# A fused two-layer decoder on one core: rows turned in fp32 before their scale is known, the context's first values after them, fp6 weights in the middle of causal attention

**Profile.** One profiled execution on the slowest core, in us unless ns is written; L12 is line 12 of the kernel. 1 busy time (PEld: TensorE's weight loads), 2 busy tenths in 40 slices (PEclk: granted clock), 3 DMA queues, 4 the chain that ended last, 5 costly groups with the idle time before them and its releaser, 6 DMA issues.

```text
span 753.8 us, 21891 instructions
## 1 busy us (share of the span) xinstructions
PE 688.1 (91%) x8586; PEld 455.8 (60%) x8592; DVE 596.2 (79%) x1457; ACT 420.1 (56%) x888; POOL 308.6 (41%) x484
## 2 busy tenths in 40 slices
PE   4799999988999999778999998999999999999995
PEld 3355565555667665324666655676677777676673
DVE  7848999987899996687998755478888877778874
ACT  2356566533444444646878786555656565655640
POOL 5226666657445542503464412133323332233331
PEclk9979999999999999979999999999999999999998
DMA  9100000000000000321000000000000001000000
GB/s 278 64 1 3 3 2 3 2 2 2 3 2 2 3 2 2 115 85 58 3 3 3 2 3 2 16 15 18 19 20 19 18 18 31 24 20 19 18 5 11
DMA packets 13257, 17.39 MB, mean 23 GB/s; under 512 B 1698, under 2 KB 7778, under 8 KB 13028
## 3 DMA queue, kind: packets, MB, share of 16 engines
q1 hardware_dynamic: 13156, 15.99, 6.9%
HBM read 10.68 MB, written 5.31 MB: 21 GB/s over the span
## 4 chain that ended last, share of the span: by engine, by line
DVE 44%; PE 43%; issue 6%; ACT 3%; POOL 2%; DMA 1%; SPq 0%; DVEq 0%; ACTq 0%; POOLq 0%
PE sA L297 13%; PE OB L297 13%; PE M L297 10%; DVE mx L1561 6%; DVE big L1523 4%; DVE xn_all L1395 3%; DVE l L1725 3%; DVE rden L1487 3%; PE sB L297 2%; DVE lmx L1685 2%; DVE f L1379 2%; DVE stats L1391 2%; DVE mm_hl L1568 2%; PE M L699 2%; DVE fitr L1541 2%
## 5 line engine op out<-in xcount | busy, mean ns | idle before, releaser
L1186 POOL TENSOR_SCALAR rs<-mom 128x1 f32<-128x1 f32 (+1 forms) x100 | 19.4, 194 | 239.8 <-DVE mom L1392 233.7
L1561 DVE TENSOR_REDUCE mx<-sA 128x8 f32<-128x1024 f32 x64 | 78.1, 1220 | 16.8 <-PE sA L297 15.5
L929 ACT ACTIVATE probs<-sB 128x1024 f32<-128x1024 f32 x64 | 65.8, 1027 | 37.4 <-PE sB L297 36.4
L1321 POOL TENSOR_TENSOR big<-big,lr 128x512 f32<-128x512 f32 x48 | 50.4, 1077 | 63.9 <-ACT lr L1089 63.9
L297 PE MATMUL sA<-zz,qk 32*128 32x512 f32 x256 | 74.0, 649 | 0.2
L297 PE MATMUL sB<-zz,qk 32*128 32x512 f32 x256 | 74.0, 651 | 0.0
L1190 POOL TENSOR_TENSOR rs<-rs,halves 128x1 f32<-128x1 f32 (+1 forms) x100 | 57.6, 576 | 8.3
L297 PE MATMUL OB<-probs,vz 128*32 128x128 f32 x1536 | 51.9, 275 | 3.6 <-DVE oT L1491 2.5
L911 ACT ACTIVATE probs<-big 128x1024 f32<-128x1024 f32 x32 | 33.7, 1054 | 34.9 <-DVE big L1523 34.9
L297 PE MATMUL OB<-probs,izero 128*32 128x128 f32 x1536 | 51.1, 274 | 0.0
L1685 DVE TENSOR_REDUCE lmx<-sA 128x4 f32<-128x1024 f32 x32 | 38.7, 1210 | 15.0 <-PE sA L297 15.0
(11 more groups left out here) (302 smaller groups left out, 1861.9 us busy)
## 6 DMA issues: line engine op xcount, KB each, us to landing
ctx_v<-xnT SPq DMA_DIRECT2D x8, 260.0 KB, 2.1
ctx_v<-ghat SPq DMA_DIRECT2D x8, 260.0 KB, 2.0
xnT<-ctx_v SPq DMA_DIRECT2D x8, 260.0 KB, 2.8
ghat<-ctx_v SPq DMA_DIRECT2D x8, 260.0 KB, 2.8
x_res<-x_dram SPq DMA_DIRECT2D x4, 256.0 KB, 4.6
wide_sb<-wide_in_dram SPq DMA_DIRECT2D x1, 1024.0 KB, 5.8
out_dram<-x_res SPq DMA_DIRECT2D x16, 64.0 KB, 2.6
lwkv<-l_wkv_dram SPq DMA_DIRECT2D x1, 512.0 KB
```

The source lines that it names most:

```text
L929: a(half_of(probs_of(ph, c), u), sB[:, :].rearrange("p (h t) -> p h t", t=T), ACT.Exp, scale=SCALE)\
L1321: p.tensor_tensor(qkn[n % 2][:, k, :].rearrange("p (h e) -> p h e", e=LD), qkr[n % 2][:, k, :].rearrange("p (h e) -> p h e", e=LD), spanne ...
L1561: v.tensor_reduce(mx[hf][:, :], sA[:, :].rearrange("p (h t) -> p h t", t=T), AX.X, ALU.max)\
```

**Timings so far.**

| what | value |
|---|---|
| median of the timed runs | 748.71 us |
| the profiled execution's own time | 755.54 us |
| its span in the trace | 753.8 us |
| mean granted TensorE clock | 0.974 of full speed |
| busy share of the span: TensorE, VectorE, ScalarE, GpSimd | 91%, 79%, 56%, 41% |
| chain that ended last | VectorE 44%, TensorE 43%, issue 6% |
| hidden layer in the trace: scale known, first gate product, last group's maximum ends | 306.71, 311.04, 328.35 us |
| four fp32 128x128 transposes into one bank (of the context) | 0.66 us |
| four bf16 128x128 transposes into one bank (of the rows) | 0.39 us |
| ScalarE, 128x1024 fp32 | 1.02 us |
| the context's values 12, 13, 14 and 15 on TensorE | 2.08, 2.04, 1.92, 1.02 us |
| the ten-odd VectorE operations of the fp6 weights | 0.63, 1.62, 1.18 and 1.68 us in four parts, at 341.0, 348.4, 356.5 and 363.6 us |

**Computes.**

```python
x = x + L0_attn(layernorm(x))
x = x + L0_xattn(layernorm(x), ctx, ctx)          # "cross attention"
x = x + L0_ffn(layernorm(x))                      # "hidden layer"
x = x + L1_attn(layernorm(x))                     # "causal attention"
x = x + L1_xattn(ctx, layernorm(x), mask, ...)    # latent attention: keys and values of the context too
x = x + L1_ffn(layernorm(x))                      # both factors in blocks of fp6

def act_fake_quant(x, clip):                      # one scale for the whole tensor
    scale = sigmoid(clip) * max(abs(x)) / 127
    return clip_(round(x / scale), -128, 127) * scale

def L0_ffn(x):                                    # 128 -> 352 -> 128
    xq = act_fake_quant(x, clip_x)
    h = act_fake_quant(silu(xq @ quant(w_gate).T) * (xq @ quant(w_up).T), clip_down)
    return h @ quant(w_down).T
```

**Change tried.** The normalised rows of each group are turned in fp32, straight after cross attention, and evicted to a tile of their own (`xT32`); they are scaled and rounded afterwards into one bf16 tile for each group, so the transposes and evictions between quantising and the products go away. The four turns stand ahead of the context's values 1 to 4 on TensorE and on ScalarE, three of them before the maximum over the tensor and the fourth after it. The clearing of the last third of `hT` goes from GpSimd to ScalarE, behind the first value's eviction. The load of ScalarE's silu table goes ahead of the fourth eviction. At the start of causal attention TensorE gets three products that nobody reads in two places, the eviction of the second sequence's turned rows goes behind the first masked keys of the first, and quantising h of sequence 4 goes one step later on VectorE. The four parts of the fp6 weights go from steps -2 to 4 to steps 16 to 22.

```diff
@@ -159,9 +159,9 @@
...
         silu = [flat_l[:, i * 512:(i + 1) * 512] for i in range(CH)]
-        xq32 = flat_l[:, 1536:2048].rearrange("p (k d) -> p k d", k=4)
-        xqb = [flat_l[:, 2048 + i * 256:2304 + i * 256].bitcast(bf16).rearrange("p (k d) -> p k d", k=4) for i in range(2)]
-        xqT = flat_l[:, 2560:2816].bitcast(bf16)
+        xT32 = [big[:, CH, 512 * g:512 * (g + 1)] for g in range(G)]
+        xq32 = flat_l[:, 1536:2048]
+        xqT = [flat_l[:, i:i + 256].bitcast(bf16) for i in (2048, 2304, 2560, 3200)]
         hq = [flat_l[:, 2816 + i * 192:3008 + i * 192].bitcast(bf16).rearrange("p (c t) -> p c t", c=CH) for i in range(2)]
...
@@ -567,30 +567,40 @@
...
             def hidden_layer():
+                def turned_rows(g):
+                    pe_until.wait_ge("x_xn", 4 * g + 4)
+                    pe_until.wait_ge("b_xT", g - 1)
+                    for k in range(4):
+                        last = transpose(M[g % 2][:, k * T:(k + 1) * T], xn_all[:, 4 * g + k, :], ident[:, :])
+                    last.then_inc(s_("b_T"), 1)
+
+                pe_until.wait_ge("x_vz", B)
+                pe_until.wait_ge("x_rope", B)
+                pe_until.wait_ge("v_cT", G)
+                pe_until.wait_ge("v_out", 1)
+                for g in range(G - 1):
+                    turned_rows(g)
+                whole_max(M[2], sc[:, 4:5], "b_amax", "b_arow", "b_atop", "b_gmax")
+                turned_rows(G - 1)
+                pe_until.wait_ge("b_xT", G)
                 for n in range(1, 5):
                     ctx_value(n, M[n % 2][:, :])
-                whole_max(M[2], sc[:, 4:5], "b_amax", "b_arow", "b_atop", "b_gmax")
                 pe_until.wait_ge("b_scales", 1)
...
                     pe_until.wait_ge("b_xq", g + 1)
-                    pe_until.wait_ge("b_xqT", g)
                     if g == 0:
                         pe_until.wait_ge("v_out", 5)
-                    wide = M[0][:, :].bitcast(bf16)
-                    for k in range(4):
-                        last = transpose(wide[:, k * T:(k + 1) * T], xqb[g % 2][:, k, :], identb[:, :])
-                    last.then_inc(s_("b_T"), 1)
                     ctx_value(6 + g, M[2][:, :])
-                    pe_until.wait_ge("b_xqT", g + 1)
                     for c in range(CH):
...
                             pe_until.wait_ge("x_P", NU)
-                        put(BB[2 * c][0:m, :], wguT[:, c, 0:m], xqT[:, :])
-                        put(BB[2 * c + 1][0:m, :], wguT[:, CH + c, 0:m], xqT[:, :]).then_inc(s_("b_gu"), 1)
+                            pe_until.wait_ge("b_xT", G)
+                        put(BB[2 * c][0:m, :], wguT[:, c, 0:m], xqT[g])
+                        put(BB[2 * c + 1][0:m, :], wguT[:, CH + c, 0:m], xqT[g]).then_inc(s_("b_gu"), 1)
                 for n in (10, 11):
...
@@ -601,6 +611,8 @@
...
                         ctx_value(12 + (u + 7) // 2, OB[:, :])
+                    if u in (-7, -5):
+                        unread(3)
                     pair("d", u, True, (("b_h", G * CH), ("b_h", G * CH)))
...
@@ -633,7 +645,7 @@
...
                             pe_until.wait_ge("d_xn", f + 1)
-                            pe_until.wait_ge("d_qkz", 2 * (f - 1))
+                            pe_until.wait_ge("d_qkz", max(2 * (f - 1), 1 if f == 1 else 0))
                             pe_until.wait_ge("d_xT", f)
...
@@ -975,14 +987,19 @@
...
                 act_until.wait_ge("a_Y", B)
-                for n in range(5):
+                ctx_valued(0, M[0][:, :])
+                a(hT[:, CH - 1, :].rearrange("p (b t) -> p b t", t=128), repeated(ident[:, :], B), ACT.Copy, scale=0.0)\
+                    .then_inc(s_("h_clear"), 1)
+                for g in range(G):
+                    if g == G - 1:
+                        nc.scalar.preload_act_table_set("silu_and_others")
+                    act_until.wait_ge("b_T", g + 1)
+                    a(xT32[g], M[g % 2][:, :], ACT.Copy).then_inc(s_("b_xT"), 1)
+                for n in range(1, 5):
                     ctx_valued(n, M[n % 2][:, :])
                 act_until.wait_ge("b_scales", 1)
-                nc.scalar.preload_act_table_set("silu_and_others")
                 ctx_valued(5, M[2][:, :])
                 for g in range(G):
-                    act_until.wait_ge("b_T", g + 1)
-                    a(xqT[:, :], M[0][:, :].bitcast(bf16)[:, 0:512], ACT.Copy).then_inc(s_("b_xqT"), 1)
                     for c in range(CH):
...
@@ -1012,6 +1029,11 @@
...
 
+            def turned(f):
+                act_until.wait_ge("d_T", f + 1)
+                act_until.wait_ge("d_v", f - 1)
+                a(xcT[f % 2][:, 0, :], M[0][:, 0:T], ACT.Copy).then_inc(s_("d_xT"), 1)
+
             def causal_attention():
...
@@ -1019,10 +1041,8 @@
...
                     f = (u + 5) // 2
-                    if u % 2 and 0 <= f < B:
-                        act_until.wait_ge("d_T", f + 1)
-                        act_until.wait_ge("d_v", f - 1)
-                        a(xcT[f % 2][:, 0, :], M[0][:, 0:T], ACT.Copy).then_inc(s_("d_xT"), 1)
+                    if u % 2 and 0 <= f < B and u != -3:
+                        turned(f)
                     f = (u + 3) // 2
...
@@ -1039,6 +1059,8 @@
...
                         masked(f, i)
+                    if u == -3:
+                        turned(f + 1)
                     first_latent(u)
...
             def l_exps(c, v):
@@ -1275,18 +1297,15 @@
...
             def quantised_x(g):
-                src = xn_all[:, 4 * g:4 * g + 4, :]
-                inverse = sc[:, 9:10].rearrange("p (c t) -> p c t", c=1).broadcast_to([128, 4, D])
                 pool_until.wait_ge("b_scales", 1)
+                pool_until.wait_ge("b_xT", g + 1)
                 pool_until.wait_ge("b_xq", g)
-                link(p.tensor_tensor(xq32, src, inverse, ALU.mult))
+                link(p.tensor_tensor(xq32, xT32[g], sc[:, 9:10].broadcast_to([128, 512]), ALU.mult))
                 link(p.tensor_scalar(xq32, xq32, QMAX, -QMAX - 1.0, ALU.min, ALU.max))
                 link(p.tensor_scalar(xq32, xq32, RNE, 1.0, ALU.add, ALU.mult))
-                pool_until.wait_ge("b_T", g - 1)
-                p.tensor_scalar(xqb[g % 2], xq32, -RNE, 1.0, ALU.add, ALU.mult).then_inc(s_("b_xq"), 1)
+                p.tensor_scalar(xqT[g], xq32, -RNE, 1.0, ALU.add, ALU.mult).then_inc(s_("b_xq"), 1)
 
             def hidden_layer():
-                p.memset(hT[:, CH - 1, :], 0.0).then_inc(s_("h_clear"), 1)
                 for g in range(1, G):
...
@@ -1603,10 +1622,11 @@
...
             def quantised_x0():
-                w = f6[:, 0:4, :]
-                link(v.tensor_scalar(w, xn_all[:, 0:4, :], sc[:, 9:10], QMAX, ALU.mult, ALU.min))
+                w = f6[:, 0:4, :].rearrange("p k d -> p (k d)")
+                dve_until.wait_ge("b_xT", 1)
+                link(v.tensor_scalar(w, xT32[0], sc[:, 9:10], QMAX, ALU.mult, ALU.min))
                 link(v.tensor_scalar(w, w, -QMAX - 1.0, RNE, ALU.max, ALU.add))
-                v.tensor_scalar(xqb[0], w, -RNE, 1.0, ALU.add, ALU.mult).then_inc(s_("b_xq"), 1)
+                v.tensor_scalar(xqT[0], w, -RNE, 1.0, ALU.add, ALU.mult).then_inc(s_("b_xq"), 1)
 
             def quantised_h(f):
...
@@ -1669,12 +1689,14 @@
...
                             moments(x_res[:, f, :], "c_mom", stats[:, f, :], mom[:, f, :])
-                        if f + 2 < 5:
+                        if f + 2 < 4:
                             quantised_h(f + 2)
...
                         maxima("d", u + 1)
-                    if u in (-2, 0, 2, 4):
-                        fp6(f1d[:, :], f1w[:, :], "w_fp6", ((u + 2) // 2,))
+                    if u == -1:
+                        quantised_h(4)
+                    if u in (16, 18, 20, 22):
+                        fp6(f1d[:, :], f1w[:, :], "w_fp6", ((u - 16) // 2,))
                     if u == 30:
...
```

**Outcome.** The edit cost 1.4% of the run time.

The changed kernel took 759.03 us (median of three runs, 758.71 to 759.05) against 748.71 us: ratio 1.0135, interval 1.0112 to 1.0158, slower by about 10 us. It was timed again beside before in a second set of runs and took 759.67 us against 750.73 us, ratio 1.0115 (1.0078 to 1.0151), 8.6 us. To read these numbers one thing is needed: the kernel before scatters with TensorE's mean granted clock, from 748.1 us (0.986) to 758.1 us (0.970) in 61 executions, and its first three were among the quickest. The changed kernel ran from 758.5 to 761.3 us in nine.

What follows compares the result with a forecast made beforehand. It took the path from cross attention to the first gate product, then VectorE's back-to-back work through four groups, as the bound. Sum: 748.7 + 3.2 (later gate product) - 0.7 (fp6 part) = 751.2 us, range 748.2 to 753.8.

Steps and rivals of the forecast that it cites:

- The step on the first gate product: After cross attention: values 1 to 4, evictions, values 5 and 6 queue behind the turns; product at about 314.3, 3.2 us later.
- the other side's case: First values to causal start: denser TensorE keeps full clock, values 6 and 12 to 14 take 1.0 us; ends at 747.6 us.
- The step on VectorE: Causal attention: fp6 part frees 1.68 us; later quantising takes back 0.6, steps 16 to 22 about 0.5; gain some 0.7 us.
- The step on the causal start: Causal start about even: unread products cost 1 to 2 us, win as much; keys 0.8 us earlier, value 15 behind them 1.0.
- The step on the clearing: Before the gate products: normalisation, 1.79 us beside GpSimd's clearing, gets short; scale 0.6 us earlier, but off the path.

Runs made afterwards that it cites:

- the start's part made alone: Kernel before plus unread products, later eviction of the second turned rows, and quantising h of sequence 4 one step later: 751.04 us against 752.54 us, ratio 0.9982.
- the hidden layer's part alone: Kernel before plus only fp32-turned rows, context's values 1 to 4 behind them, and ScalarE's clearing and table load: 756.75 us against 752.54 us, ratio 1.0065.

**Why the prediction was wrong.**

The forecast was 751.2 us with a range up to 753.8; it came out at 759.03 us. The direction was right. The main cause was named, but its term was half its size, and a second term, forecast as a gain, was a loss.

**The main cause: the context's values 1 to 4 now stand between the turned rows and the gate products, and run there at the lower clock.** These values are four 128x512 fp32 products of the context with the value weights of layer 1. Before, TensorE did them in 3.8 us while the last rows were normalised, where nobody waited for them. In the changed kernel they take 6.7 us, and an eviction, value 5, another eviction and value 6 follow in a row. The first gate product comes 14.4 us after the last normalisation starts; it was 8.4 us, and 7.3 us in a second profile of the same kernel. With nothing but the four values put behind the maximum, the kernel before became 4.6 us slower (ratio 1.0061, 1.0034 to 1.0088). With the values put ahead again in the changed kernel, and the clearing on GpSimd, it took 755.6 us instead of 759.7 us; set against before in each case it is 2.9 us, with about 3.5 us of uncertainty. Timed once more beside before, the whole change cost 8.6 us (5.9 to 11.3), and the values' place is about half of it. By the traces, the way from the last normalisation to VectorE's first product took 14.3 us with the values alone moved, 15.8 us in the changed kernel, 10.9 us with the values put ahead again, and 8.5 to 9.8 us before.

**The step on the first gate product: order right, size wrong.** The prediction reckoned four values at 4.1 us and a first gate product 3.2 us later than before; it came 6.0 us later. The chain up to the values was sized well: the last turned group was evicted 4.1 us after the last normalisation started (predicted 4.2). The step that failed is the clock. TensorE waited 1.15 us for the last eviction, had been busy for 2.99 of the 5 us up to 300 us, and was then granted 0.57 and 0.75 of full in the next ten, which is 1.2 GHz for most of the values; four products took 6.68 us, 2.6 us over the estimate. TensorE's thin work ahead of the values is what goes with the lower clock: where the same four values were moved alone, TensorE had waited 4.19 us, the clock was 0.55 and 0.77 and they took 5.64 us; where they follow straight on cross attention, the clock was 1.00 and they took 3.8 us (0.94 us each). The Trainium skill, "TensorE: Matmul & The Clock Gate", Part 1, The HAM clock gate, says that activity releases the throttle; the trace agrees: TensorE ran the values back to back at 0.50 from 302 to 307 us and had 1.00 from 308 us on. The prediction had seen the low clock in before (value 6 in 2.04 us) and took its disappearance as the other side's case; it should have carried its growth as a term.

**The step on VectorE: forecast as a gain of 0.7 us, measured as a loss.** The forecast's own terms, 1.68 less 0.6 less 0.5, give 0.6 us. The fp6 part taken from the early steps was priced at its whole 1.68 us, and gave 0.4 to 0.7 us (steps 4 to 16 in 43.2 to 43.5 us, before 43.9), because the chain behind it then runs over TensorE's products and ScalarE. At the new place 0.5 us was forecast and 1.6 us were paid (steps 16 to 22 in 23.3 us, before 21.7): that TensorE is the limit there left VectorE less room than these parts need, which also grew there, the second from 1.6 to 2.2 us and the third from 1.2 to 1.7 us. Quantising h of sequence 4 between the first two maxima delayed the second by 0.5 us (forecast 0.6). The cast behind it took 0.59 us beside a GpSimd product instead of 0.32, and TensorE waited for it:

```profile
349.49 0.32 PE L297 MATMUL M<-identb,mm_hl 128*64 128x128 bf16 x1 [2.38 <-DVE mm_hl L1588]
```

By step 4 the stretch was 1.7 us longer in the changed kernel (17.0 us, before 15.3). With both moves undone it was 16.3 us, so 0.7 us of it is the quantising (with the fp6 weights moved alone the stretch stayed at 15.3); the other 1.0 us goes with a longer stretch at the lower clock (granted 0.66, 0.50, 0.50 and 0.63 in four windows of 2 us, where before had 1.00, 0.60, 0.54 and 1.00), which the sum did not hold. Altogether the two moves cost 1.8 us in the trace. In the timed runs the changed kernel without them took 756.5 us, 3.2 us less, in runs beside a before of 749.7 us; against before in each case that is 3.1 us, with about 4 us of uncertainty.

**The step on the causal start: about even, as forecast, though not for its reasons.** From the end of the hidden layer to the first maxima it took 14.4 us, inside the 14.2 to 14.9 us of before. With the start's part made alone it took 15.1 us. The first three unread products ran at the lower clock for the most part (1.49 us), the second three at the full one (0.81 us). An earlier full clock can't be put down to them: value 14, behind all six, took 1.03 us, and so it did in the second profile of before, without any.

**The step on the clearing: right, and worth nothing.** Away from GpSimd's clearing the normalisation took 0.35 us instead of 1.79, and the scale was known 1.0 us earlier (forecast 0.6). Nothing used it, since the values and what follows them came later. The Trainium skill, "SBUF — State Buffer", section "Who interferes with whom", says that a tensor_scalar of VectorE can wait for a whole instruction of GpSimd; the trace agrees: the 1.79 us end 0.08 us behind the clearing of 1.80 us (304.39 and 304.31 us).

**What stays open.** The first difference, 10.3 us, is 1.7 us above the second, 8.6 us. The 61 executions of before span 10 us with the granted clock, so this can be its draw; no run isolates it. The two traces of before alone differ by 2.1 us from the last normalisation to the maxima of step 22, which makes the changed kernel's stretch 8.3 or 10.4 us longer. The causal start and the fp6 move, each made alone, showed no difference in whole runs (ratios 0.9982 and 0.9994, both intervals across 1), while undoing VectorE's moves in the changed kernel gave 3.2 us; whether they cost more there, or the runs alone were too scattered, was not settled. Nor was it settled which part of the change brings the longer stretch at the lower clock in the first steps: the kernel with the hidden layer's part alone had 16.6 us there too, and the one with the values alone moved 15.3.

**What to carry to other kernels.**

Work that hides in a wait has a price of zero only there: before it is moved, ask what fills the old place and what waits at the new one. Size products that follow a thinly used stretch of TensorE by their rows at the lower clock, here 6.7 us for four instead of 3.8. And an operation that was on the path gives back only what the next limit leaves (here 0.6 of 1.7 us), while at a place where the engine seems to have room it can still cost: here 1.6 us for four parts of together 5.9 us.

**What was not expected of the hardware.**

- The granted clock moved whole stretches of one unchanged kernel: 748.1 us at a mean of 0.986 and 758.1 us at 0.970. In four traces in which the code up to there was that of before, value 6 took 2.04 us in two and 1.10 us in the other two.
- Three unread bf16 products after a stretch at 1.2 GHz did not restore the full clock at once: the value behind them took 1.33 us (1.50 us in the changed kernel), and 1.86 and 2.04 us in the two traces of before without them; at the full clock it is 1.03 us.
- A cast of 128x8 elements on VectorE took 0.17 us alone, 0.32 us at its place before, where it ended with an operation of GpSimd, and 0.59 us when it began 0.27 us into a 0.83 us product of GpSimd.
